# ScalarE's gates and silus of the scan stage in one piece behind slot 5, instead of two pieces behind slots 3 and 5

**Profile.** How to read it: one execution, slowest core, us unless ns; L and a number is a source line. 1 busy time by engine, 2 the same in 40 slices (tenths; PEclk the granted TensorE clock), 3 DMA queues, 4 the chain that set the end, 5 groups by cost and what they waited for, 6 DMA issues and landing times. The chain is left out here.

```text
span 1906.6 us, 23474 instructions
## 1 busy us (share of the span) xinstructions
PE 1589.0 (83%) x6634; PEld 682.5 (36%) x6651; DVE 1206.0 (63%) x1739; ACT 1054.3 (55%) x1633; POOL 554.0 (29%) x363
## 2 busy tenths in 40 slices
PE   5678888887865899999975897589999999793898
PEld 1334334343432344444432443123332332241443
DVE  7778889787854222222247476668888887146675
ACT  3788978889630011111112544267777777567675
POOL 1478576777804100001042288100000000300000
PEclk7789979889988899999997799589999999895999
DMA  5102002020743114467266033643333332300000
GB/s 174 39 18 67 28 18 62 18 61 23 264 169 127 50 45 154 142 232 281 94 173 198 25 116 124 149 78 76 80 77 72 72 79 48 116 0 1 23 33 33
DMA packets 133386, 173.29 MB, mean 91 GB/s; under 512 B 34773, under 2 KB 89175, under 8 KB 132295
## 3 DMA queue, kind: packets, MB, share of 16 engines
q1 hardware_dynamic: 116296, 130.82, 24.2%
q0 software_dynamic: 8880, 29.11, 4.4%
q10 hardware_dynamic: 8144, 12.57, 2.1%
HBM read 109.26 MB, written 54.79 MB: 86 GB/s over the span
## 5 line engine op out<-in xcount | busy, mean ns | idle before, releaser
L1599 ACT ACTIVATE a_pr<-a_t 128x512 f32<-128x512 f32 x512 | 293.1, 596 | 105.5 <-PE a_t L1713 96.0
L1631 DVE TENSOR_REDUCE a_mx<-a_s 128x2 f32<-128x1024 f32 x256 | 305.7, 1220 | 71.9 <-PE a_s L1693 68.5
L447 DVE TENSOR_TENSOR_SCAN m_hs<-m_dA,m_d 128x512 f32<-128x512 f32 x256 | 298.3, 1205 | 70.4 <-PE m_d L584 37.1
L255 POOL TENSOR_TENSOR m_hs<-m_hs,m_C 128x1024 f32<-128x1024 f32 x128 | 301.6, 2368 | 134.9 <-DVE m_hs L447 134.3
L584 PE MATMUL m_d<-ident_sb,m_dBuT 128*128 128x128 f32 x1024 | 169.9, 300 | 56.5 <-ACT m_dBuT L332 47.0
L856 ACT ACTIVATE e_sg<-e_gu 128x256 f32<-128x256 f32 x63 | 24.2, 384 | 333.7 <-PE e_gu L1097 313.1
L1713 PE MATMUL a_t<-a_qs,a_ks 99*128 99x512 bf16 x512 | 197.3, 390 | 6.9 <-ACT a_pr L1599 3.3
L584 PEld LDWEIGHTS m_d<-ident_sb,m_dBuT 128*128 128x128 f32 x1024 | 122.3, 151 | 204.8 <-DVE m_hs L447 89.6
L353 ACT ACTIVATE m_dA<-m_dt,m_negA 128x512 f32<-128x512 f32 x256 | 172.9, 712 | 30.6 <-DVE m_hs L447 30.2
L1693 PE MATMUL a_s<-a_ks,a_qs 96*128 96x512 bf16 x512 | 162.6, 401 | 31.2 <-DMA a_ks<-qk_dram 28.9
L1097 PE MATMUL e_gu<-e_w,e_xgT 128*128 x376 | 169.3, 593 | 0.9 <-issue 0.9
(11 more groups left out here) (285 smaller groups left out, 2383.4 us busy)
## 6 DMA issues: line engine op xcount, KB each, us to landing
e_w<-in_ex_gu SPq DMA_DIRECT2D x16, 1024.0 KB, 6.4
qk_dram<-q_parts SPq DMA_DIRECT2D x32, 384.0 KB, 2.5
a_qs<-qk_dram SPq DMA_DIRECT2D x192, 64.0 KB, 2.9
a_ks<-qk_dram SPq DMA_DIRECT2D x192, 64.0 KB, 2.9
xg_dram<-zeros_sb SPq DMA_DIRECT2D x2, 6016.0 KB, 28.3
e_xg<-xg_dram ACTq DMA_DIRECT2D x47, 256.0 KB, 2.7
yg_dram<-e_yo POOLq DMA_DIRECT2D x47, 256.0 KB, 2.3
m_C<-c_dram SPq DMA_DIRECT2D x64, 128.0 KB, 2.9
```

Source lines behind the costliest of these rows:

```text
L255: pool.tensor_tensor(hs[:, J % RH], hs[:, J % RH], C2[:, N % RC].unsqueeze(1).broadcast_to([P, 2, L]), ALU.mult).then_inc(s_hc, 1)
L447: dve.tensor_tensor_scan(hs[:, J % RH, h], dA[:, j % RA], pd[j % RD][:], 0.0, ALU.mult, ALU.add)\
L1599: act.activation(pr[:, r % 2, h, kt], pst[kt % 2][:], ACT.Exp).then_inc(s_e, 1)
L1631: dve.tensor_reduce(mx[:, r % 2, h * TB + 2 * c:h * TB + 2 * c + 2], psc[c][:], AX.X, ALU.max)\
```

**Old kernel.**

| what | value |
|---|---|
| time, median of 3 runs | 1906.74 us (1904.99 to 1908.97) |
| the profiled execution's own time | 1908.27 us |
| its span | 1906.6 us |
| TensorE busy, whole span | 1589.0 us (83%) |
| VectorE busy, whole span | 1206.0 us (63%) |
| ScalarE busy, whole span | 1054.3 us (55%) |
| ScalarE busy, 60 to 500 us | 377.9 of 440 us |
| VectorE busy, 60 to 500 us | 370.3 of 440 us |
| TensorE busy, 60 to 500 us | 356.1 of 440 us |
| mean granted TensorE clock, whole span | 0.91 |

**Task.**

```python
x = jnp.einsum('bld,ed->bel', hidden_states, in_proj_w)
xc = conv(x, conv_w)                      # causal, 4 taps, by channel
x = silu(xc + conv_b[None, :, None])
x_dbl = jnp.einsum('bdl,ed->bel', x, x_proj_w)
dt_low, Bm, Cm = jnp.split(x_dbl, [dt_rank, dt_rank + d_state], axis=1)
dt = softplus(jnp.einsum('brl,dr->bdl', dt_low, dt_proj_w) + dt_proj_b[None, :, None])
A = -jnp.exp(A_log)
# for every l:
dA = jnp.exp(d[..., None] * A)
state = state * dA + (d * u)[..., None] * b[:, None, :]
y = jnp.einsum('bdn,bn->bd', state, c)
# then
y = y + D[None, :, None] * x
y = y * silu(z)                           # z is the layer-normed x of the residual stream
```

**Modification.** The piece behind slot 3 keeps the square root (batch 0 alone) and, in the last batch, its gates. In the first three batches the four gates and the first two silus of the next batch leave slot 3 and stand behind slot 5, with the two silus that were already there; the order there is gates, then silus. One preload of the Exp and Ln table goes, and with it one change to the Silu table.

```diff
                 if s == 3:
                     if b == 0:
                         act.wait_ge(s_ln, LN_VAR)
                         act.activation(rstd[:], rstd[:], ACT.Sqrt).then_inc(s_sd, 1)
-                    if p < B:
-                        silu(p, (0, 1))
+                    if p == B:
+                        gates(b)
+                        act.preload_act_table_set("natural_log_exp_and_others")
+                if s == 5 and p < B:
                     gates(b)
-                    act.preload_act_table_set("natural_log_exp_and_others")
-                if s == 5 and p < B:
-                    silu(p, (2, 3))
+                    silu(p, range(E4))
                     act.preload_act_table_set("natural_log_exp_and_others")
                 if p < B:
                     if s == 8:
                         copy_xdbl(p)
```

**Outcome.** Change in run time: +1.2%.

| | before | with the change |
|---|---|---|
| median | 1910.83 us (1904.99 to 1920.87, 10 runs) | 1934.80 us (1924.37 to 1938.26, 9 runs) |
| ratio to before | | 1.0115, 95% interval 1.0089 to 1.0140 |
| the profiled execution's own time | 1908.27 us | 1929.64 us |
| its span | 1906.6 us | 1928.0 us |

The kernel became 1.15% slower, about 22 us by the ratio (the two medians of the table lie 24.0 us apart, the two profiled spans 21.4). ScalarE has less to do, as the change intends: the page after has it busy for 1048.4 us instead of 1054.3, with five table loads fewer. The cost is in waits.

What follows compares the result with a forecast made beforehand. VectorE and ScalarE were taken to alternate as the scan stage's limit, with ScalarE late from slot 8 on. Three delays of slot 8, 4.1 + 4.1 + 2.1 = 10.3 us with nothing given back, led to 1917 us, range 1911 to 1921 us.

Steps and rivals of the forecast that it cites:

- The place and length of the piece: ScalarE behind slot 5, just ahead of slot 8's scaled inputs: piece grows from 3.9 to 8.1 us, 4.2 us more.
- The table loads saved: ScalarE behind slot 3, first three batches: two 1.28 us loads removed each (one returns in the first), where ScalarE had time.
- The size of the direct term: Scan stage, first three batches: slot 8 comes 2.1 us later in the first, 4.1 in second and third, 10.3 us together.
- What lies behind the late slots only shifts: Behind slot 8 and in later stages: VectorE or ScalarE releases everything, so nothing is given back and later stages only shift.
- The strongest way to the other side: Scan stage: rings absorb the longer piece, five saved loads give 6.4 us, 1900.3 us; chance of over 0.2% faster 0.05.

**Why the prediction was wrong.**

The main cause of the measured outcome is the one that was forecast: ScalarE's piece behind slot 5, just ahead of the scaled inputs that slot 8 waits for, grew from 3.9 to 8.0 us, and VectorE's wait there grew from 2.20 to 6.59 us in the second batch. Slots 5 to 8 of the first three batches lost 11.5 us. It is half of what was measured: the kernel took 22 us more (1934.8 us, ratio 1.0115), where 10.3 us more and at most 1921 us had been predicted. About 4 us of the distance between 1917 and 1934.8 us are the starting point: the forecast was added to 1906.74 us, the median of three runs, and ten runs gave 1910.83. Counted as a difference, 22 us still lie above the 14 us that the range allowed.

- **The place and length of the piece: right.** The same piece one slot earlier, with the same loads saved, cost 0.47% instead of 1.15%; the kernel before with 3.2 us of useless activations added behind slot 5, and nothing moved, cost 0.73%; with the gates put back behind slot 3 and the four silus left together behind slot 5 it cost 0.36%.
- **The table loads saved: right.** The prediction counted them as worth nothing behind slot 3, since ScalarE waited there. Put back by themselves, they left the ratio at 1.0115, and the scans between slots 1 and 8 stood where they had within 0.03 us. The Trainium skill, in "ScalarE: Activation LUTs", section "Table sets: the hidden batching unit", says to batch activations by set; the trace agrees that this saves loads (five here), and shows that saving a load in idle time is worth nothing. The Trainium skill, in the same page's section "What ACT_TABLE_LOAD costs", has 1283 ns for the load, as in this trace, and a further drain of about 1380 ns at a switch of set; here the load starts 0.02 us after the activation before it ended, and the next activation 1.29 us after the load's start, so the measurement decides: 1.31 us in all from one activation to the next.
- **The size of the direct term, the later start of slot 8 in three batches: nearly right.** 10.3 us forecast, 11.5 measured. In the second and third batch 4.4 us each instead of 4.1; 0.47 us of it is the turn of slot 8 itself, which took 1.12 instead of 0.65 us. In the first batch it was 2.7 instead of 2.1.
- **What lies behind the late slots only shifts: the step that failed.** The sum had the three delays of slot 8 (4.1 + 4.1 + 2.1 us), took all later work as shifted, and had no term for TensorE, as if its speed didn't change. With the change TensorE stood idle for 5.80 us ahead of slot 8 instead of 1.88, and its granted clock over the next slot was 0.66 instead of 1.00; slot 8 to 9 took 5.6 us instead of 3.75 in the second batch and 5.9 instead of 3.75 in the third (in the first it was slow before as well, 5.36 us). That is 3.3 us net. The test: the changed kernel, with 30 useless transposes put into that idle time in each of three batches, left VectorE waiting nearly as long for ScalarE (6.13 us), brought the slot back to 3.75 us in all three batches, and brought the kernel from 1.0115 to 1.0052, 12 us less. In the profiled executions 6.3 of these lie in slots 5 to 9, 1.6 of which the kernel before loses too. So TensorE's clock accounts for 4.7 us that are placed (3.3, and 1.4 in the slower turns of slot 8 itself, which are part of the 11.5), and the other 5.7 us that came back lie in later slots and behind the scan stage, or in executions that were not profiled; that they are all the clock's is argued, not shown. The Trainium skill, in "TensorE: Matmul & The Clock Gate", section "HAM oscillation — how this bites in real kernels", says that waits inside a kernel send TensorE's clock down and that the work behind the wait then starts slow. The trace agrees: 1.00 behind 1.88 us of waiting and 0.66 behind 5.80, in the second batch.
- **The strongest way to the other side** (ScalarE's total work sets the length of the stage, so that five loads fewer give 1900.3 us) did not come about: ScalarE's work fell by 5.9 us and its waits for scans rose from 30.2 to 49.5 us.

What stays open is about 7 of the 22 us. In the profiled execution 3.7 us net lie between slot 13 and the end of the batches, of which the first batch lost 5.8 with the clock at 0.81 instead of 0.89; in 24 such stretches of eight kernels the time went with the granted clock, from 64.9 us at 0.89 to 70.7 at 0.81, and the kernel before itself had 64.9 in one batch and 70.4 in the next. Another 2.3 us lie behind the scan stage, where all the kernels that were tried are 1.6 to 3.4 us longer than the one profiled execution of the kernel before. The kernel with the two loads put back measured the same ratio, and these two alone have a mean granted clock of 0.901 and 0.9005 over all their executions, where the kernel before has 0.909 and the other five 0.907 to 0.909. So the rest goes with a lower clock as well. Keeping TensorE busy ahead of slot 8 raised that mean to 0.9085, so part of it hangs on that idle time. But the kernel before with useless activations on ScalarE left TensorE idle nearly as long (5.0 us) and has no such loss: its first batch took 65.1 us behind slot 13, as before (64.9). What sets the clock in those slots was not isolated.

**What to carry to other kernels.**

When work is moved on an engine that is late only in some slots, count the length of each piece between the last input that the others had and the next that they need; a saved load in a slot where the engine waits is worth nothing, and added length ahead of a needed input was paid in full here (a piece 4.05 us longer made slot 8 come 4.4 us later). Then ask what the new wait does to TensorE: where it grows by some microseconds, expect the work behind it at the lower clock and give it a term (here 1.9 to 2.1 us for each such wait). If a cheap test is wanted, put useless matmuls in that idle time and see what comes back.

**What the runs showed of the hardware.**

TensorE's granted clock changes with small differences in waiting: over slot 8 to 9 it was 1.00 behind a wait of 1.88 us and 0.66 behind one of 5.80. So a kernel can win by useless work: 30 transposes of 128x128, 3.44 us together, put into that wait in each of three batches, made the changed kernel some 12 us quicker.

In 24 stretches from slot 13 to the end of a batch the time went with the granted clock: 64.9 us at 0.89, 68.3 at 0.88, 70.7 at 0.81. From run to run the kernel before varies in the same way without any change, from 1903.44 us at a mean clock of 0.916 to 1918.22 us at 0.904; one profiled execution can't place an effect of a few microseconds there.
